# Moving routing statistics into the bucket stage, and the split of the next expert's weights to ScalarE and GpSimd

## What was changed

The statistics of group q (`stats_group`: seven row statistics, seven aggregations, one add) and what follows the square root (`scale_group`: reciprocal, multiply, three copies) leave the routing loop. Both are now called in the bucket loop, at the second and the fifth block after the group is complete; the last group's come after the loop. ScalarE takes all 14 square roots before its routing loop. In the expert stage ScalarE makes the high parts after its first-layer work of an expert's first quad. GpSimd makes half of the low parts when the first quad's `hT` is complete and half when the second quad's is, each time before it sends that quad's rows.

```diff
@@ gpsimd, expert stage
             def send(pair):
                 for q in range(2 * QUADS):
                     n = pair * (2 * QUADS) + q
+                    if q % QUADS < 2 and not (isinstance(pair, int) and pair == NE // 2 - 1 and q >= QUADS):
+
+                        pool.wait_ge(f_hl, n * KF + KF)
+                        pool.sem_inc(s_taken, 1)
+                        for c in range(WCH // 2):
+                            weights_low(pair * 2 + q // QUADS + 1, q % QUADS * (WCH // 2) + c, 1 - q // QUADS)
                     for i in range(QT):
...
-                    if q % QUADS == 0 and not (isinstance(pair, int) and pair == NE // 2 - 1 and q):
-                        for c in range(WCH):
-                            weights_low(pair * 2 + q // QUADS + 1, c, 1 - q // QUADS)
@@ vector, bucket stage
+                        q = it * 2 + i // GB - 1
+                        if not (head and i < GB):
+                            if i % GB == 1:
+                                stats_group(q, 1 - i // GB)
+                            if i % GB == 4:
+                                scale_group(q, 1 - i // GB)
...
                 dve.nop().then_inc(s_graph, 1)
+                stats_group(LASTG, LASTG % 2)
+                scale_group(LASTG, LASTG % 2)
@@ vector, routing
-            for q in range(2):
-                stats_group(q, q)
-                scale_group(q, q)
...
-                    if ahead:
-                        stats_group(q + 2, h)
                     dve.wait_ge(r_pos, q + 1)
...
-                    if ahead:
-                        scale_group(q + 2, h)
@@ vector, expert stage
                     if within == 0:
                         taken()
-                        if not (last and q):
-
-                            weights_high(pair * 2 + q // QUADS + 1, 1 - q // QUADS)
@@ scalar, routing
-            root(0, 0, r_var, r_sd)
+            for q in range(GROUPS):
+                root(q, q % 2, r_var, r_sd)
...
-                        if j == GB - 2 and not (isinstance(q, int) and q == LASTG):
-                            root(q + 1, 1 - h, r_var, r_sd)
@@ scalar, expert stage
+            def weights_high(e, h):
+
+                act.wait_ge(s_ew, e * 48 + 48)
+                nc.scalar.activation(w1p[h][:, 0, :, :], w1s[:, :, :], ACT.Copy)
+                nc.scalar.activation(w2p[h][:, 0, :, :], w2s[:, :, :], ACT.Copy).then_inc(s_whi, 1)
...
                     if q % QUADS == 0:
                         taken()
+                        if not (isinstance(pair, int) and pair == NE // 2 - 1 and q):
+                            weights_high(pair * 2 + q // QUADS + 1, 1 - q // QUADS)
```

More of the change, by code:

```diff
@@ L968, in _, with stats_group, scale_group @@
             dve.nop().then_inc(s_tables, 1)
+            def stats_group(q, h):
+                dve.wait_ge(s_xr, q + 1)
+                norm_stats(lambda j: xr[:, bass.ds(q * GB + j, 1), 0:D].rearrange("p a d -> p (a d)"), h, r_var)
+            def scale_group(q, h):
+                dve.wait_ge(r_sd, q + 1)
+                group = lambda c: xr[:, bass.ds(q * GB, GB), c]
+                nc.vector.reciprocal(rs[:, h, :], sd[:, h, :])
+                dve.drain()
+                nc.vector.tensor_copy(group(RSTD), rs[:, h, :])
+                nc.vector.scalar_tensor_tensor(small[:, 0, :], mv[:, h, :, 0], -1.0, rs[:, h, :], ALU.mult, ALU.mult)
+                dve.drain()
+                nc.vector.tensor_copy(group(NMR), small[:, 0, :])
+                nc.vector.tensor_copy(group(TOK), tokp1[:, bass.ds(q * GB, GB)]).then_inc(r_rs, 1)
             is_local = dve.value_load(flag_i[0:1, 0:1], min_val=0, max_val=1)
@@ L1086, in _, with norms @@
                                             ALU.max, ALU.min).then_inc(u_idx, 1)
+                def norms(it):
+                    for h in range(2):
+                        stats_group(it * 2 + h, h)
+                        scale_group(it * 2 + h, h)
+                turns(dve, GROUPS // 2, norms)
                 dve.nop()
@@ L1091, in _, with first_weights @@
             dve.wait_ge(s_gate, 48)
[L1093 to L1106, removed]
-            for q in range(2):
-                stats_group(q, q)
-                scale_group(q, q)
[L1112 to L1116, removed]
+            def first_weights():
+                dve.wait_ge(s_ew, 48)
+                nc.vector.tensor_copy(w1p[0][:, 0, :, :], w1s[:, :, :])
+                nc.vector.tensor_copy(w2p[0][:, 0, :, :], w2s[:, :, :]).then_inc(s_whi, 1)
             def route(it):
@@ L1121, in route @@
                     if isinstance(it, int) and q == 1:
-                        weights_high(0, 0)
-                    ahead = not (isinstance(it, int) and q >= LASTG - 1)
+                        first_weights()
                     group = lambda c: xr[:, bass.ds(q * GB, GB), c]
```

## The computation

```python
x = x + segment_sum((layernorm(x) @ W)[dst] * edge_weight[:, None], src)     # graph layer
h = layernorm(x)
probs = softmax(h @ gate_w + gate_b)
idx, prb = argmax(probs), max(probs)
pos = (cumsum(one_hot(idx)) * one_hot(idx)).sum(-1) - 1
kept = pos < C                                                                # C = 1954
buf[idx, pos] = h                                                             # dropped if not kept
y = relu(buf @ w1 + b1) @ w2 + b2                                             # per expert
x = x + nan_to_num(y[idx, pos] * (prb * kept))
```

## Where the time went without the edit

| | |
|---|---|
| median of 3 runs | 3001.97 us (3000.01 to 3002.29) |
| the profiled execution | 3002.98 us, span 3001.2 us |
| TensorE busy | 2599.6 us, 87% |
| VectorE busy | 2334.0 us, 78% |
| ScalarE busy | 1080.0 us, 36% |
| GpSimd busy | 1375.3 us, 46% |
| mean granted TensorE clock | 0.925 |

### One profiled run, no edit

The page is one execution under the profiler, slowest core; times in us unless marked ns, Lnnn a source line. Parts: engine busy times, 40 slices in busy tenths (PEclk is TensorE's granted clock), DMA queues, the critical chain, the costliest instruction groups (busy, mean ns, idle before and its releaser), DMA issues.

```text
span 3001.2 us, 62001 instructions
## 1 busy us (share of the span) xinstructions
PE 2599.6 (87%) x18931; PEld 2316.1 (77%) x18932; DVE 2334.0 (78%) x6108; ACT 1080.0 (36%) x2271; POOL 1375.3 (46%) x1365
## 2 busy tenths in 40 slices
PE   5657776899999999799999999999775988989896
PEld 5646565888888888688888888888664878878886
DVE  7978988888888888588787887887554777777775
ACT  1224444666666666300000000000564433444342
POOL 1012222566666676655555555555364243332223
PEclk9879999999999999899999999999555989999998
DMA  9983333899999999998888888887712031221121
GB/s 321 404 322 113 120 111 110 309 357 357 360 352 361 353 361 358 342 372 290 266 267 266 267 261 268 264 264 234 242 68 102 30 104 48 72 75 38 65 70 38
DMA packets 277499, 674.14 MB, mean 225 GB/s; under 512 B 44619, under 2 KB 112860, under 8 KB 277327
## 3 DMA queue, kind: packets, MB, share of 16 engines
q0 software_dynamic: 145920, 469.77, 44.3%
q1 hardware_dynamic: 131407, 202.33, 19.6%
HBM read 351.44 MB, written 376.23 MB: 242 GB/s over the span
## 4 chain that ended last, share of the span: by engine, by line
PE 70%; DVE 8%; ACT 6%; SPq 6%; issue 4%; DVEq 2%; DMA 2%; POOL 1%; ACTq 0%; POOLq 0%
PE ps L1639 28%; PE ps L1607 13%; PE ps L1743 9%; PE ps L1730 6%; ACT msg L1369 4%; SPq L494 4%; PE ps L1596 3%; DVE hT L1240 3%; PE ps L1539 3%; PE ps L1570 2%; PE ps L1585 2%; SPq L488 1%; DMA xin<-in_x_dram 1%; PE ps L1562 1%; DVE stats L794 1%
## 5 line engine op out<-in xcount | busy, mean ns | idle before, releaser
L1639 PE MATMUL ps<-msg 128*128 128x256 f32 x3920 | 848.7, 380 | 15.9 <-DVE msg L1056 15.9
L1639 PEld LDWEIGHTS ps<-msg 128*128 128x128 f32 x3920 | 747.5, 191 | 116.9 <-DVE msg L1056 16.1
L701 POOL DMA_INDIRECT msg<-bounce,take_ring x490 | 488.6, 997 | 358.1 <-issue 355.3
L683 POOL DMA_INDIRECT bounce<-msg,put x448 | 484.0, 1080 | 242.7 <-issue 134.0
L1607 PE MATMUL ps<-win,oht 128*128 128x256 f32 x3584 | 543.6, 294 | 48.1 <-ACT msg L1369 48.1
L1369 ACT ACTIVATE msg<-ps 128x512 f32<-128x512 f32 x896 | 487.1, 595 | 238.9 <-PE ps L1607 238.9
L1056 DVE TENSOR_SCALAR msg<-iota,codes,msg 128x128 f32<-128x128 f32 x1960 | 550.8, 355 | 17.9
L1607 PEld LDWEIGHTS ps<-win,oht 128*128 128x128 f32 x3584 | 458.4, 190 | 93.9 <-ACT msg L1369 85.7
L1019 DVE TENSOR_SCALAR oht<-ps,iota_p 128x512 fp32r<-128x512 f32 x448 | 305.4, 744 | 118.2 <-PE ps L1596 117.2
L769 POOL DMA_INDIRECT out_dram<-res,fidx x128 | 138.8, 1084 | 476.9 <-DVE res L1264 431.8
L1743 PE MATMUL ps<-w2p,hT 128*128 128x256 f32 x2304 | 304.6, 294 | 54.8 <-DVE hT L1240 54.6
(11 more groups left out here) (222 smaller groups left out, 3116.6 us busy)
## 6 DMA issues: line engine op xcount, KB each, us to landing
bounce<-zero SPq DMA_DIRECT2D x13, 3612.0 KB, 33.9
win<-support_dram SPq DMA_DIRECT2D x112, 256.0 KB, 6.2
support_dram<-sout SPq DMA_DIRECT2D x14, 1792.0 KB, 6.6
buf<-zero SPq DMA_DIRECT2D x13, 1280.0 KB, 14.6
fin_rows<-buf SPq DMA_DIRECT2D x32, 520.0 KB, 3.7
xin<-in_x_dram SPq DMA_DIRECT2D x13, 896.0 KB, 5.1
xr<-in_x_dram SPq DMA_DIRECT2D x13, 896.0 KB, 19.1
out_dram<-xr SPq DMA_DIRECT2D x13, 896.0 KB
```

What stands on the lines that cost most here:

```text
L683: pool.indirect_dma_start(out=bounce, out_offset=bass.IndirectOffsetOnAxis(ap=put[:, k, r:r + 1], axis=0), in_=msg[:, k * PL + r, :], in_o ...
L701: pool.indirect_dma_start(out=msg[:, slot, :], out_offset=None, in_=bounce, in_offset=bass.IndirectOffsetOnAxis(ap=take_ring[:, i // GB, i ...
L1639: done = nc.tensor.matmul(ps[:, i % 2, 0:D], oh2(slot)[:, k, :], msg[:, slot, k * D:(k + 1) * D], start=j == 0 and k == 0, stop=j == BPL - ...
```

## On the chip

Change in run time: -2.5%.

| | before | after |
|---|---|---|
| median | 3001.9 us (3000.01 to 3002.29) | 2927.82 us (2923.52 to 2929.65) |
| ratio, 95% interval | | 0.9752 (0.9735 to 0.9769) |
| span of the profiled execution | 3001.2 us | 2927.7 us |
| last bucket matmul ends | 2106.1 us | 2106.8 us |
| first expert matmul starts | 2319.9 us | 2278.8 us |

The account below looks back on a forecast made before the run. Each stage had another bound: TensorE waiting for VectorE (experts), GpSimd's sends next after VectorE and ScalarE work leaves (routing), TensorE (buckets). Sum: 3002 - 77 - 40 + 5 = 2890 us, range 2860 to 2935.

Parts of the forecast that it names:

- the expert stage's term: Expert stage: moving the high and low parts saves 11 us at each of 7 experts, about 77 us.
- Bucket stage: Bucket stage: 14 x 5 us of VectorE work are added, nearly all hidden in its slack; 5 us allowed.
- Routing: Routing: statistics and table loads leave the loop, GpSimd's issue limits next, about 135 us in place of 200; about 40 us saved.
- The stall: Expert stage: while GpSimd makes low parts VectorE gets almost nothing done, read as both sharing SBUF access; TensorE waits once per expert.
- the first part of the term: Expert stage: the quad disturbed by GpSimd's low parts lasts 32.4 us, where an undisturbed one takes about 23.5.
- ScalarE, held up too, costs the next one some 2 more.: Expert stage: the quad after the stalled one also loses some 2 us, through ScalarE; counted within the 11 per expert.
- GpSimd's work fits under the second layer: Expert stage: low parts, 5 us at a time, go under the second layer, about 11.7 us long, where VectorE has little to do.

## Looking back

### Why the prediction was right, and where it was wrong

Measured: 2927.8 us, 74 us less; forecast 2890 us, in a range of 2860 to 2935. The time lies 7 us inside the upper end: the routing and bucket terms came out, the expert stage's term was more than twice what came, and the width of the range took that up. The main cause of the gain has two parts. With the statistics moved alone the kernel took 2959.0 us, 42 us less. The other 31 us came in the expert stage, 5 us with the copies moved to ScalarE (2953.8 us), and 26 us with GpSimd's subtractions taken out of VectorE's way.

**Bucket stage: nearly all of the added work is hidden, 5 us allowed.** Right. VectorE's busy time in the stage's window of 100 us rose from 77.4 to 84.3 us, TensorE stayed without a gap, and the last bucket matmul ended at 2106.8 instead of 2106.1 us. Nothing was given back.

**Routing: about 40 us, with GpSimd's sends and first low parts as the next limit.** Right. The first expert matmul starts at 2278.8 instead of 2319.9 us, 41 us earlier. The forecast had the sends and the low parts take about 135 us behind 25 us of start and first group. They took 137.4 us, from 2130.9 to 2268.3 us, behind 24.8. Before, GpSimd waited 2.8 to 4.8 us for slots between every two groups; now it waits 3.3 us in all, at the first three of these places, and never from 2162 us on. TensorE came close to being the limit: in the first three groups a chain of its matmuls and transposes is what GpSimd waits for, and from 2162 to 2241 us it was busy 77.8 of 79 us, at a granted clock of 0.50. So faster sends alone should bring little more, which was not tried. Nor was it tried how the 42 us divide between VectorE's statistics and ScalarE's square roots, whose table loads left routing with them.

**The stall: GpSimd's subtractions hold VectorE.** Right. With eight of them in a row one 0.69 us subtraction of VectorE took up to 10.76 us; with GpSimd's cut to a sixteenth of their columns for five of seven experts, the longest at those experts was 0.75 us, the kernel lost 25 us, and the experts with whole ones kept their stall. The Trainium skill ("SBUF — State Buffer", section "Who interferes with whom") says that VectorE and GpSimd share one pair of SBUF's ports, given to one of them exclusively for a whole instruction, and that an instruction of VectorE with two SBUF inputs contends with GpSimd's reads. The traces agree on these two kinds of step: the long subtraction, which makes the low part of `hT`, the first layer's results, reads SBUF twice; the step that makes the next quad's transposed rows reads PSUM and SBUF, and in the kernel after took its usual 1.22 us inside a stretch of GpSimd's subtractions (at 2458.09 us, in 2457.07 to 2462.11). Steps with a single input, in SBUF, suffered too, though less: three of them took 1.36 to 1.52 us beside GpSimd's subtractions instead of 0.42 or 0.43.

**The expert stage: 7 experts x 11 = about 77 us should go.** This is the step that failed. The forecast put down a second quad's whole excess over 23.5 us, 9 us, and 2 us of the next quad to GpSimd. Only about 32 us went. Behind the stall stood a second wait. The third quad's rows are loaded into the buffer that the first quad frees, and ScalarE normalizes them in the middle of the second quad's first layer, ahead of half of that layer's results. The change makes the load later as well: GpSimd's first half waits for ScalarE's copies, and so meets VectorE's finishing of the first quad, whose end now comes late. In the five experts with a third quad the load was issued 7.6 to 9.5 us into the second quad instead of 5.3 to 5.6 us, and ScalarE waited 3.9 to 6.1 us for it instead of 1.7 to 2.3. With a buffer for each quad and the loads issued an expert ahead the kernel took 2891.4 us, 36 us less, and the second quads with a third one behind them lasted 23.5 to 24.9 us instead of 27.5 to 30.4. About half of this shows as TensorE's own busy time, which fell from 590.9 to 572.5 us in the expert stage; in one expert's second quad the granted clock was 0.89 before, 0.94 after and 1.00 with the early loads. The same edit to the kernel before was worth 10 us (2991.7 us), because there the longer hold hid most of it. Between the two kernels with early loads the seven second quads differ by 59.5 us (233.8 and 174.3 in sum), close to 7 x 9 = 63: the first part of the term was the right size for GpSimd's hold once nothing else stood behind it, and the 2 us more per expert were not part of it.

**"ScalarE, held up too, costs the next one some 2 more."** Wrong. Those 2.3 us (25.8 against 23.5) fall on third quads that a fourth follows, three times and not seven, and are the same wait for rows: they stayed when GpSimd's hold went, and left with the early loads, in the kernel before too.

**GpSimd's work fits under the second layer.** It does not where it has to wait for ScalarE: it started 7.2 us into a second layer of 12.0 us (2431.61 - 2424.43), and ended 1.4 us after it. Moving both halves one quad later spared the first quad's finishing (13 us less in five experts), but experts with only two live quads then had their successor's first layer wait 13.5 us for the weights, and the kernel took 2936.5 us, 9 us more.

### What to carry to other kernels

When a stall is taken away, ask what else arrives in its shadow: read for each buffer that the waiting stretch reuses when its load is issued and when its first reader needs it. A piece of work moved into slack is safe only if its start is sure; find what releases it, and what runs there when it starts late. Where stages run a number of turns that depends on the data, read the shortest case by itself: it gained most from this change, and lost most when the weights were made one quad later.

### What was not expected of the hardware

In the kernel before one subtraction of VectorE, both inputs in SBUF, took 10.76 us: it got through none of the gaps between eight subtractions of GpSimd that followed each other with nothing between them (9.9 us in all), and by the trace it had started ahead of the first of them (at 2500.20 us, against 2500.55):

```profile
2500.20 10.76 DVE L1240 TENSOR_TENSOR hT<-h,hT 128x512 fp32r<-128x512 f32 x1
```

The Trainium skill ("SBUF — State Buffer", section "Summary: rules for kernel authors") describes the blocking as one of the instruction issued second, until the first one finishes. The measurement differs: the step that had started first was held, and through eight instructions. In each of the four kernels that make the eight in a row this happened at all seven experts: the subtraction took 6.7 to 10.8 us and ended behind the last of the eight.

In the kernel after VectorE's steps did get through one by one: four took 1.36, 1.52, 1.51 and 1.63 us instead of 0.43, 0.42, 0.42 and 0.69 us, and GpSimd's four took 6.07 instead of 4.99 us. What makes the difference was not tried. Two inputs in SBUF do not make it by themselves: a multiplication of VectorE with two such inputs, at 2299.38 us in the kernel after, took 1.78 us and ended while GpSimd was in the third of four subtractions.

TensorE stayed near its lower clock through the whole of routing in both kernels, although its busy share rose with the change; in the last 100 us of the bucket stage ahead of it, without a gap, the granted clock was 1.00. What ends the high level there stays open.
